# One program part for attention, feed-forward and GRU, a transposed feed-forward result, and down products between up products

### What does this kernel compute?

```python
x = x + gate1 * attn_out
x2 = _ln(x) * (1.0 + scale2) + shift2
h = gelu(x2 @ ffn_w1 + ffn_b1)             # 256 -> 1024
x = x + gate2 * (h @ ffn_w2 + ffn_b2)      # 1024 -> 256
...
def cell(h, x):
    gi = x @ W_ih + b_ih
    gh = h @ W_hh + b_hh
    r = sigmoid(i_r + h_r); z = sigmoid(i_z + h_z)
    n = tanh(i_n + r * h_n)
    return (1.0 - z) * n + z * h
x = x + scan(cell, initial_state, x)        # 128 steps, one after the other
```

### What does the change do?

The GRU's instructions follow the third layer's in the same program part: each engine passes on by itself, and semaphores alone order the work. In the feed-forward the stream `m.X` (after attention) is turned ahead of the down products, and ScalarE copies it to `xT` with the gated bias added. The down products of the two output halves go to two PSUM banks, and VectorE writes gate times product plus `xT` straight to `x3T`, which is already in the form that the GRU reads. For row 1, the down products of chunk j-2 follow the up products of chunk j. The doubling of the stream on GpSimd waits until VectorE has normalised row 1. The identity lies in a wider tile with 32 zero columns behind it, `inject` multiplies by 128 columns of it in place of 98, and the clearing of PSUM ahead of step 0 is gone. The GRU's tiles lie in `cond_w` and are cleared during attention. At the end, the residual is put into PSUM by TensorE during step 113, the states are added there by products with the identity, and two engines copy the result out.

```diff
-        m.ident = sb("ident", [P, P])
+        m.window = sb("window", [P, P + SLAB])
+        m.ident = m.window[:, 0:P]
...
-        phase_attention(nc, a, m, sem)
-        phase_gru(nc, a, m, sem, out)
+        phase_attention(nc, a, m, sem, out)
...
             h.out_proj(B - 1, 3)
-            f.down(0, 0)
+            f.turn_x3(0)
+            for j in range(feed.MC):
+                f.down(0, j, 0)
             h.turn_back(B - 1)
-            f.down(0, 1)
+            for j in range(feed.MC):
+                f.down(0, j, 1)
             for c in range(1, B):
                 f.turn_x(c)
-                f.turn_back(c - 1)
                 f.up(c, 0)
                 f.up(c, 1)
-                f.turn_x3(c - 1)
+                f.turn_x3(c)
                 for j in range(2, feed.MC):
                     f.up(c, j)
+                    for k in range(KT):
+                        f.down(c, j - 2, k)
                 for k in range(KT):
-                    f.down(c, k)
-            f.turn_back(B - 1)
-            f.turn_x3(B - 1)
+                    for j in range(feed.MC - 2, feed.MC):
+                        f.down(c, j, k)
+            gru_tensor(nc, pe, m, gru, feed)
         @block.scalar
         def _(act):
@@ -835,13 +841,15 @@
                     h.copy_pt(b, g)
...
+            f.copy_x3(0)
             for c in range(1, B):
                 f.gelu(c, 0)
                 f.gelu(c, 1)
-                f.copy_x3(c - 1)
+                f.copy_x3(c)
                 for j in range(2, feed.MC):
                     f.gelu(c, j)
-            f.copy_x3(B - 1)
+            preload(ACT.Sigmoid)
+            gru_scalar(nc, act, m, gru)
         @block.vector
...
+                    if g == 0 and b == 0:
+                        gru_set_up(nc, dve, m, gru)
...
             f.norm_x(B - 1)
-            f.gate(0)
             f.modulate(1)
-            f.add(0)
-            f.gate(1)
-            f.add(1)
+            f.take_x3(0)
+            f.take_x3(1)
+            gru_vector(nc, dve, m, gru)
...
+            pool.wait_ge(feed.xn_s, B)
             h.both(B - 1)
-            pool.wait_ge(m.gru_loaded, 16 * GRU_LOADS)
-            nc.gpsimd.tensor_tensor(m.gi_bias[:, 0, 0:2 * UNITS], m.gi_bias[:, 0, 0:2 * UNITS], m.gi_bias[:, 1, 0:2 * UNITS], ALU.add)
-            nc.gpsimd.tensor_copy(m.gi[:].rearrange("p c (g f) -> p c g f", g=4)[:, :, 1],
-                                  m.gi_bias[:, 1, 2 * UNITS:].unsqueeze(1).broadcast_to([P, BLOCKS, UNITS]))
+            gru_gpsimd(nc, pool, m, gru)
...
-    HB, XB, RB, X3B = (HeadAttention.QB, HeadAttention.KB), HeadAttention.VB, HeadAttention.TB, HeadAttention.OB
+    HB, DB, X3B = (HeadAttention.QB, HeadAttention.KB), (HeadAttention.VB, HeadAttention.TB), HeadAttention.OB
+    XB = (HeadAttention.VB, HeadAttention.SB)
...
-        if c > 0:
-            pe.wait_ge(s.fo_s, c)
         for k in range(KT):
-            mm = nc.tensor.transpose(bank(s.XB, k * P, (k + 1) * P), s.xn[:, k * P:(k + 1) * P], m.ident[:])
+            mm = nc.tensor.transpose(bank(s.XB[c], k * P, (k + 1) * P), s.xn[:, k * P:(k + 1) * P], m.ident)
         mm.then_inc(s.xT_ps, 1)
     def up(c, j):
@@ -1558,34 +1563,27 @@
             mm = nc.tensor.matmul(bank(s.HB[j % 2], 0, P), s.w1[:, k, j * P:(j + 1) * P], s.x2T[:, k], start=(k == 0), stop=(k == KT - 1))
         mm.then_inc(s.h_ps, 1)
-    def down(c, k):
-        for j in range(s.MC):
-            if k == 0:
-                pe.wait_ge(s.h_s, s.MC * c + j + 1)
-            mm = nc.tensor.matmul(bank(s.XB, k * P, (k + 1) * P), s.w2[:, j, k * P:(k + 1) * P], s.hT[:, j], start=(j == 0), stop=(j == s.MC - 1))
-        mm.then_inc(s.o_ps, 1)
-    def turn_back(c):
-        pe.wait_ge(s.fo_s, c + 1)
+    def down(c, j, k):
+        if k == 0:
+            pe.wait_ge(s.h_s, s.MC * c + j + 1)
+        if c > 0 and j == 0 and k == 0:
+            pe.wait_ge(s.x3T_s, KT * c)
+        mm = nc.tensor.matmul(bank(s.DB[k], 0, P), s.w2[:, j, k * P:(k + 1) * P], s.hT[:, j], start=(j == 0), stop=(j == s.MC - 1))
+        if j == s.MC - 1:
+            mm.then_inc(s.o_ps, 1)
+    def turn_x3(c):
+        pe.wait_ge(m.doubled, c + 1)
         if c > 0:
-            pe.wait_ge(s.x3_s, c)
+            pe.wait_ge(s.xT_s, c)
         for k in range(KT):
-            mm = nc.tensor.transpose(bank(s.RB, k * P, (k + 1) * P), s.fo[:, k], m.ident[:])
-        mm.then_inc(s.back_ps, 1)
-    def turn_x3(c):
-        pe.wait_ge(s.x3_s, c + 1)
-        if c > 0:
-            pe.wait_ge(s.x3T_s, c)
-        for k in range(KT):
-            mm = nc.tensor.transpose(bank(s.X3B, k * P, (k + 1) * P), m.X[:, c, k * P:(k + 1) * P], m.ident[:])
+            mm = nc.tensor.transpose(bank(s.X3B, k * P, (k + 1) * P), m.X[:, c, k * P:(k + 1) * P], m.ident)
         mm.then_inc(s.x3T_ps, 1)
...
-        nc.scalar.activation(m.x3T[:].rearrange("p k (t b) -> p b k t", b=B)[:, c],
-                             bank(s.X3B, 0, D).rearrange("p (k t) -> p k t", k=KT), ACT.Copy).then_inc(s.x3T_s, 1)
+        for k in range(KT):
+            ins = nc.scalar.activation(s.xT[:, c, k], bank(s.X3B, k * P, (k + 1) * P), ACT.Identity, bias=col(m.gb, KT + k, c))
+        ins.then_inc(s.xT_s, 1)
...
-    def gate(c):
-        dve.wait_ge(s.o_ps, KT * (c + 1))
-        if c > 0:
-            dve.wait_ge(s.back_ps, c)
+    def take_x3(c):
+        dve.wait_ge(s.xT_s, c + 1)
         for k in range(KT):
-            ins = nc.vector.tensor_scalar(s.fo[:, k], bank(s.XB, k * P, (k + 1) * P), col(m.ada, 5 * KT + k, c), col(m.gb, 2 + k, c),
-                                          ALU.mult, ALU.add)
-        ins.then_inc(s.fo_s, 1)
-    def add(c):
-        dve.wait_ge(s.back_ps, c + 1)
-        dve.wait_ge(m.doubled, c + 1)
-        nc.vector.tensor_tensor(row(m.X, c), row(m.X, c), bank(s.RB, 0, D), ALU.add).then_inc(s.x3_s, 1)
+            dve.wait_ge(s.o_ps, KT * c + k + 1)
+            nc.vector.scalar_tensor_tensor(out=m.x3T[:, k].rearrange("p (t b) -> p b t", b=B)[:, c], in0=bank(s.DB[k], 0, P),
+                                           scalar=col(m.ada, 5 * KT + k, c), in1=s.xT[:, c, k], op0=ALU.mult,
+                                           op1=ALU.add).then_inc(s.x3T_s, 1)
...
+    def inject(t):
+        c, at = divmod(t, STEPS)
+        if at == 0:
+            pe.wait_ge(s.gi_s, 2 * (c + 1))
+        for g, f in ((s.R, slice(0, 1)), (s.HID, slice(1, 2)), (s.Z, slice(2, 4))):
+            mm = nc.tensor.matmul(m.ps[:, g + t % 2, 0:s.gi[:, c, f].free_size()], m.window[:, B * at:B * at + P],
+                                  s.gi[:, c, f], start=True, stop=False, skip_group_check=True)
+        mm.then_inc(s.injected, 1)
...
-            def inject(t):
-                c, at = divmod(t, STEPS)
-                if at == 0:
-                    pe.wait_ge(gi_s, 2 * (c + 1))
-                for g, f in ((R, slice(0, 1)), (HID, slice(1, 2)), (Z, slice(2, 4))):
-                    mm = nc.tensor.matmul(m.ps[0:REACH, g + t % 2, 0:gi[:, c, f].free_size()], m.ident[:, B * at:B * at + REACH],
-                                          gi[:, c, f], start=True, stop=False, skip_group_check=True)
-                mm.then_inc(injected, 1)
...
+    def residual():
+        for b in range(B):
+            for k in range(KT):
+                nc.tensor.matmul(m.ps[:, s.GI + b, k * P:(k + 1) * P], m.x3T[:, k].rearrange("p (t b) -> p b t", b=B)[:, b], m.ident,
+                                 start=(k == 0), stop=False, skip_group_check=True)
+    pe.wait_ge(m.dma_w[1], 16)
+    pe.wait_ge(feed.x3T_s, KT * B)
+    for part in range(2):
+        for k in range(KT):
+            block_share(0, part, k)
+    pe.wait_ge(s.set_s, 1)
+    pe.wait_ge(s.bias_s, 1)
+    inject(0)
+    for t in range(N):
+        gates(t)
+        c, at = divmod(t, STEPS)
+        if c + 1 < BLOCKS and 1 <= at <= 4:
+            block_share(c + 1, (at - 1) // KT, (at - 1) % KT)
+        if t + 1 < N:
+            inject(t + 1)
+        if t == N - STEPS + 1:
+            residual()
+    pe.wait_ge(s.state_s, N)
+    every = s.states.rearrange("p (t s) -> p t s", s=STRIDE)
+    for b in range(B):
+        natural = m.ps[:, s.GI + b, 0:D].rearrange("p (j k u) -> p k j u", j=QUADS, k=KT)
+        for k in range(KT):
+            mm = nc.tensor.matmul(natural[:, k], every[:, 2:N + 2, 3 * (KT * b + k) + 1], m.ident,
+                                  start=False, stop=(k == KT - 1), skip_group_check=True)
+        mm.then_inc(s.back_ps, 1)
...
+    act.wait_ge(s.back_ps, 2)
+    nc.scalar.activation(s.res[:, D:2 * D], m.ps[:, s.GI + 1, 0:D], ACT.Copy).then_inc(s.copied_too, 1)
...
+def gru_set_up(nc, dve, m, s):
+    v = nc.vector
+    v.memset(s.rz, 0.0)
+    v.memset(s.z3, 0.0).then_inc(s.cleared, 1)
+    v.memset(s.states[:, 0:2 * STRIDE], 0.0).then_inc(s.cleared, 1)
+    dve.wait_ge(s.cleared, 2)
+    dve.wait_ge(m.gru_loaded, 16 * GRU_LOADS)
+    v.memset(s.z3[:, 0:3 * COLS].rearrange("p (c s) -> p c s", s=3)[:, :, 1], -1.0)
```

(113 more changed lines are left out.)

134 lines of the change are left out of this document (21 added, 113 removed).

### Where does the old version spend its time?

The page is one execution under the profiler, slowest core; times in us unless marked ns, Lnnn a source line. Parts: engine busy times, 40 slices in busy tenths (PEclk is TensorE's granted clock), DMA queues, the critical chain, the costliest instruction groups (busy, mean ns, idle before and its releaser), DMA issues.

```text
span 466.3 us, 18674 instructions; the slowest of 8 cores (454.5 to 466.3 us)
## 1 busy us (share of the span) xinstructions
PE 393.9 (84%) x8380; PEld 295.8 (63%) x8380; DVE 279.8 (60%) x998; ACT 149.7 (32%) x602; POOL 28.6 (6%) x42
## 2 busy tenths in 40 slices
PE   4044899968699999987899999999999999999996
PEld 2011444424377999877777777777777777777774
DVE  3554451574434333423068787887887887788776
ACT  1001323637622323241333333333333333323332
POOL 8300000000002001201000000000000000000000
PEclk9999999988999999999979999999999999999999
DMA  3322264999000000000000000000000000000000
GB/s 62 103 104 75 87 216 148 326 253 344 12 0 1 1 2 1 1 1 1 0 4 4 4 4 5 4 4 6 4 4 4 4 4 4 6 4 4 5 3 25
DMA packets 12901, 21.52 MB, mean 46 GB/s; under 512 B 3314, under 2 KB 10454, under 8 KB 12566
## 3 DMA queue, kind: packets, MB, share of 16 engines
q1 hardware_dynamic: 12512, 20.24, 14.2%
q10 hardware_dynamic: 310, 0.10, 0.1%
HBM read 18.84 MB, written 1.44 MB: 44 GB/s over the span
## 4 chain that ended last, share of the span: by engine, by line
DVE 25%; PE 22%; issue 3%; ACT 0%; DVEq 0%
PE ps L1752 15%; DVE work L1835 6%; DVE work L1830 6%; DVE work L1828 5%; PE ps L1747 5%; DVE work L1838 4%; DVE work L1833 4%; PE ps L1735 1%; ACT work L1796 0%; DVE ps L1811 0%; PE ps L1787 0%; DVE work L1843 0%; DVEq L1728 0%; DVE gi L1816 0%; DVE work L1805 0%
## 5 line engine op out<-in xcount | busy, mean ns | idle before, releaser
L1752 PE MATMUL ps<-w_hh,work 128*2 128x64 f32 x6144 | 112.1, 220 | 15.4 <-DVE work L1838 5.9
L1752 PEld LDWEIGHTS ps<-w_hh,work 128*2 128x2 f32 x6144 | 86.9, 85 | 42.9 <-DVE work L1838 38.9
L1747 PE MATMUL ps<-gi,ident 128*98 128x64 f32 (+1 forms) x768 | 104.6, 273 | 0.9 <-DVE gi L1816 0.9
L1747 PEld LDWEIGHTS ps<-gi,ident 128*98 128x98 f32 x768 | 77.1, 167 | 17.0 <-issue 3.2
L1794 ACT ACTIVATE work<-work 128x4 f32<-128x4 f32 x128 | 26.4, 207 | 139.2 <-DVE work L1828 139.2
L1828 DVE STREAM_TRANSPOSE work<-ps 128x64 f32<-128x64 f32 x128 | 32.2, 252 | 30.2 <-PE ps L1752 29.1
L1823 DVE STREAM_TRANSPOSE work<-ps 128x64 f32<-128x64 f32 x128 | 38.8, 303 | 5.2 <-PE ps L1747 4.5
L1835 DVE STREAM_TRANSPOSE work<-work 128x64 f32<-128x64 f32 x128 | 37.6, 294 | 1.6 <-ACT work L1796 1.2
L1830 DVE STREAM_TRANSPOSE work<-ps 128x64 f32<-128x64 f32 x128 | 38.1, 297 | 0.4 <-PE ps L1752 0.4
L904 DVE TENSOR_REDUCE cols<-ps 128x2 f32<-128x512 f32 x32 | 21.2, 688 | 27.2 <-PE ps L401 26.7
L401 PE MATMUL ps<-ring 75*128 75x256 bf16 x64 | 18.5, 413 | 18.6 <-DMA ring<-k_scratch 17.3
(11 more groups left out here) (184 smaller groups left out, 419.0 us busy)
## 6 DMA issues: line engine op xcount, KB each, us to landing
big<-in_L_cond_qkv_w SPq DMA_DIRECT2D x1, 6144.0 KB, 27.5
ring<-in_L_cond_out_w SPq DMA_DIRECT2D x1, 2048.0 KB, 14.3
ring<-in_L_cond_ffn_w SPq DMA_DIRECT2D x2, 1024.0 KB, 13.0
cond_w<-in_L_cond_ada_w SPq DMA_DIRECT2D x1, 1536.0 KB, 9.2
ring<-q_scratch SPq DMA_DIRECT2D x4, 288.0 KB
ring<-k_scratch SPq DMA_DIRECT2D x4, 288.0 KB
k_scratch<-work SPq DMA_DIRECT2D x4, 192.0 KB, 5.9
w_qkv<-in_L_cond_W_qkv SPq DMA_DIRECT2D x1, 768.0 KB, 7.1
```

What stands on the lines that cost most here:

```text
L1747: mm = nc.tensor.matmul(m.ps[0:REACH, g + t % 2, 0:gi[:, c, f].free_size()], m.ident[:, B * at:B * at + REACH], gi[:, c, f], start=True, s ...
L1752: return nc.tensor.matmul(m.ps[SLAB * j:SLAB * j + B, g + t % 2, 0:w.free_size()], state, w, tile_position=(0, SLAB * j), skip_group_check ...
```

### What were the times without the change?

| | |
|---|---|
| time, median of 3 runs | 466.88 us |
| profiled execution | 467.99 us, span of its slowest core 466.3 us |
| span and mean granted clock, cores 0 to 7 | 454.5 to 466.3 us, 0.911 to 0.982 |
| slowest core (core 1) | 466.3 us, clock 0.981 |
| TensorE busy | 393.9 us (84%) |
| VectorE busy | 279.8 us (60%) |
| ScalarE busy | 149.7 us (32%) |
| first products of the GRU's step 0 | at 236.29 us |
| last state of the GRU ready, turning back begins | at 462.65 us |

### What did the forecast say?

TensorE was taken to bound the feed-forward, and the GRU to be a chain of 128 serial steps. 3.4 + 1.2 + 0.6 + 2.0 - 2.8 - 0.9 + 0.3 = 3.8 us saved of 466.9: 463.0 us, range 458.5 to 468.0.

### What happened to the run time?

The edit saved 0.71% of the run time.

| | before | after |
|---|---|---|
| time, median of 13 runs | 467.12 us | 463.88 us |
| profiled execution | 467.99 us | 462.83 us |
| span of the slowest core | 466.3 us | 460.8 us |
| TensorE, VectorE, ScalarE busy | 84%, 60%, 32% | 88%, 62%, 33% |

The ratio of the times is 0.9929, with a 95% interval of 0.9904 to 0.9953: the kernel is 3.3 us faster, by 467.12 times 0.0071. The cores reach the feed-forward at different times (row 0's first up product starts between 194.0 and 204.5 us before).

What follows compares the result with a forecast made beforehand.

Steps and rivals of the forecast that it cites:

- passage, last down product to step 0's gates: Between feed-forward and GRU: 6.1 us shrink to about 2.7 us, so 3.4 us are saved.
- row 1 starts earlier: Feed-forward: row 1's normalisation no longer meets GpSimd's doubling nor waits for the gate; 0.6 us saved.
- down products between up products: Row 1's feed-forward: down products fill the waits for GELU; the 9.6 us stage takes 8.4, saving 1.2 us.
- clock, row 1 and steps 0 and 1: After both idle stretches the clock stands at 0.50; shorter gaps should avoid most of this, saving another 2 us.
- wider injection, 28 share steps: GRU: weights grow from 98 to 128 columns; plain steps have room, 28 share steps lose 0.1 us each, 2.8 us.
- residual's products in step 113: GRU step 113: the residual products placed there cost 0.9 us.
- the end: After the last GRU step: a shorter end returns 0.3 us.
- its own four terms: Passage's remainder: one VectorE operation about 0.4 us, block's products 0.94, bias 0.4, injection 0.75; given as about 2.7 us.
- The strongest way to the other side: GRU: if plain steps lack room too, 128 steps lose 0.12 us each, 15 us; about 475 us; no separate chance.

### Why the prediction's time was right, and which steps missed

The forecast was 463.0 us, and 463.88 was measured, against 467.12 before. The main cause of the outcome: the way from row 0's first up product to the scan of step 0 became 6.45 us shorter (33.93 to 27.48 us, medians of the cores) and the next step 1.0 us, but the change itself brought 4.15 us of new work onto the serial path of the GRU and the end. With these new costs taken out (98 weight columns in the injection again, the residual's products spread over four steps, transposes and an addition at the end as before) the kernel took 458.94 us, a ratio of 0.9836 to the kernel before against 0.9929 with them.

| us | forecast | measured |
|---|---|---|
| passage, last down product to step 0's gates | -3.4 | -3.17 |
| row 1 starts earlier | -0.6 | -0.86 |
| down products between up products | -1.2 | -0.54 |
| clock, row 1 and steps 0 and 1 | -2.0 | -2.87 |
| wider injection, 28 share steps | +2.8 | +2.3 |
| residual's products in step 113 | +0.9 | +0.85 |
| the end | -0.3 | +1.0 |
| sum | -3.8 | -3.29 |

The "passage" is the time from row 1's last down product to the first products of step 0; a "share step" is one of the 28 GRU steps in which TensorE also computes a part of the next block's input products. 466.9 less 3.8 is 463.1, which the forecast gave as 463.0.

**The passage.** That the gate, two turns, an addition, a copy, the meeting and the clearing would fall away for one VectorE operation held: 6.10 us became 2.93. The forecast put 2.7 us for what remains; its own four terms (0.4, 0.94, 0.4 and 0.75) add up to 2.49, without the short idle times between engines (0.54 us ahead of the block's products, 0.69 us ahead of the injection). Little of the gain is the meeting's own length: with the meeting point put back alone, the passage was 0.33 us longer on the cores whose clock held. About half a microsecond of it is the clock, for the gates followed the injection's start after 1.31 us at 0.50 and after 0.83 us at 1.00.

**Row 1's earlier start.** Two reasons were given, at 0.6 us together, and row 1's up products came 0.86 us sooner after row 0's. No run took these reasons apart, but the traces show both. First the kernel before, then the changed one:

```profile
217.77 0.80 DVE L1629 TENSOR_SCALAR work<-work,cols 128x256 f32<-128x256 f32 x1 [0.66 <-POOL cols L1667]
219.36 0.41 PE L1547 MATMUL ps<-ident,work 128*128 128x128 f32 x2 [1.79 <-DVE work L1647]
```

```profile
217.12 0.41 DVE L1628 TENSOR_SCALAR work<-work,cols 128x256 f32<-128x256 f32 x1 [0.66 <-POOL cols L1659]
217.59 0.44 PE L1552 MATMUL ps<-window,work 128*128 128x128 f32 x2 [0.67 <-DVE work L1628]
```

VectorE's normalisation took 0.80 us while GpSimd doubled the stream beside it and 0.41 without, on every core. Its turning on TensorE then came 0.79 us after its end, behind the gate of row 0, and now comes 0.06 us after. Of these 1.1 us some 0.2 were lost again, as the normalisation itself starts later behind row 0's first up product.

**The clock.** It was forecast that shorter gaps would keep the clock up, at about 2 us. They did, and it was worth more, 2.9 us: the first scan after the gates came 0.58 us sooner, the next step fell from 2.74 to 1.75 us, and row 1 gained 1.3 us of its 1.84 us from it (the remaining 0.54 is what came back when the down products alone were put behind the up products). The forecast had the steps right, 1.6 us for two of them (2.74 and 2.35 us for 1.74 each), and so left only 0.4 us for row 1: that is the part that was mis-sized. In the kernel before, the one core whose clock stayed up in row 1 took 8.24 us there, the seven others 9.56 to 9.64. The cause was shown: with a VectorE memset of 2.62 us put ahead of the GRU, and no meeting point, TensorE idled 3.88 us in place of 0.54, and the granted clock fell from 1.00 to 0.50 on all eight cores. The kernel's gap stands near the edge: with the meeting point back, four of eight cores fell to 0.50 in the profiled execution, and the kernel took 465.70 us, a ratio of 0.9975 to the kernel before against 0.9929 without the meeting, so 2.1 us more (give or take 1.7), of which the meeting's own length is only 0.33. The Trainium skill, in "TensorE: Matmul & The Clock Gate", section "Part 1: The HAM clock gate", says that an idle TensorE drops to 1.2 GHz and that the activity is watched by a counter that runs on by itself and does not start with the kernel; by that rule the same instructions can keep the clock on one core and lose it on another. The traces agree so far as they go: the four cores that fell and the four that did not ran the same program, and so did the one core and the seven in the kernel before. The counter itself no trace here shows.

**The order of the down products.** Mixing the products was to fill TensorE's waits for GELU, and the forecast counted the whole difference between row 1's 9.6 us and TensorE's own 8.4 us as such waits. Its own figures, 64 records at 0.12 us and a turn of 0.44, give 8.1 and not 8.4, and the stage came down to 7.75. Most of what it gained was the half clock and not the waits: with the order put back alone the stage lost 0.54 us, not 1.2, and the clock stayed at 1.00. The mechanism was right and the term was mis-sized. Clock and order together were put at 1.6 us for row 1 and brought 1.84.

**The injection.** This is the product that puts a step's input rows into PSUM. The forecast that its 128 weight columns in place of 98 cost time only where a step has a share of the next block's products held in both halves: plain steps stayed at 1.74 us, share steps went from 1.74 and 1.76 to 1.78 and 1.88, 0.33 us per block of 16 steps, so 0.08 us a share step and not 0.1. With 98 columns put back alone the 127 intervals between the scans fell, in all, from 224.8 to 222.2 us, the ratio from 0.9929 to 0.9862. The strongest way to the other side, that plain steps have no room either and the kernel takes 475 us, did not happen: TensorE's weight load still idles 0.21 us before their gates, waiting for the state, where it idled 0.36 us before. The Trainium skill, in "TensorE: Matmul & The Clock Gate", section "LDWEIGHTS (loading the stationary operand)", says that the load's time goes with the number of columns, columns divided by 1.2 in ns; by that figure six loads of 30 more columns would take 0.15 us longer, an estimate, and the traces have 0.59 us for the six and 0.74 us: the difference agrees.

**The end.** This step failed in sign. The forecast took the new end to be shorter by 0.3 us, without a working. It put at nothing that true float32 products replace transposes: eight records in 2.01 us for four in 0.71, and the time from the last scan to the end went from 3.83 to 4.82 us. The two engines that copy the result out did not work side by side either, for ScalarE's copy (0.39 us) began 0.45 us after VectorE's (0.42 us) had ended, behind the second row's products. With the transposes and the addition put back the end was 3.93 us.

**The total.** That it came out within 0.9 us was partly luck, for the errors cancelled: the clock gave 0.9 us more than forecast, row 1's start 0.3 more, and the injection cost 0.5 less, while the mixed products gave 0.7 less, the passage 0.2 less and the end cost 1.3 more. The account's 3.3 us, the 3.3 us of the timed ratio and the 3.6 us from row 0's first up product to the last instruction agree within what single steps scatter: the kernel before had single steps of 2.07 to 2.20 us on two of its cores.

### What carries over to other kernels?

A shorter gap ahead of a serial stage can pay twice, once by its own length and once by TensorE's clock; read the granted clock in the windows on both sides of a gap. Where a stage takes longer than its records, ask first how much of it ran at 0.50 and only then how much was waiting: here it was 1.3 us of the one and 0.54 of the other. Before work is moved onto TensorE within a serial loop, ask for each kind of step how long TensorE idles ahead of it: 0.15 us more cost nothing in 98 plain steps and 2.3 us in 28 full ones. Folding an addition into a product pays only if the product isn't dearer than the transpose and addition that it replaces: here the float32 products took twice the records of the transposes, 2.01 us for 0.71, to save an addition of 0.76.

### What did the runs show of the hardware that was not expected?

The cost of an idle TensorE is uneven over the cores: with one and the same program, a passage that was 0.33 us longer left four cores at a clock of 1.00 and put four at 0.50, and since the slowest core sets the time, the kernel lost about 2.1 us. In the kernel before, seven cores ran part of row 1's feed-forward at 0.50 and one did not.

A weight load of the same shape (128x128, float32) took 0.13 us a record in the last transposes, 0.13 in the residual's products of step 113 (1.02 us for eight loads), and 0.23 in the last products (1.82 for eight), where the states lie 16 elements apart and the result goes to PSUM in pieces of 32 columns. Which of the two slows it was not tried; the last transposes read the same states, as far apart, so the spacing alone did not slow those. The Trainium skill, in "SBUF — State Buffer", section "Door 1: The DMA port swizzle", has a note that a read which crosses to a new 16-byte line at each element pays for it, and that non-contiguous PSUM access slows matmuls; no run here separates the two.
